# First batch of a cross-attention and mixture-of-experts kernel sent to its experts through DRAM, its output projection moved into units 10 to 15

## The chip, the cores and the metric

The kernel runs on one core of a Trainium2 chip. A core has five engines that run side by side: TensorE (PE, matrix products into PSUM), VectorE (DVE), ScalarE (ACT), GpSimd (POOL), and SyncE (SP), which here only issues DMAs. They wait for one another through semaphores that the program names. The metric is the device time of one execution in microseconds (us); lower is better.

## The reference, cut to what matters

Two batches of 512 tokens with 256 values each. A cross-attention with 16 heads over 1,024 context rows comes first, then a feed-forward layer in which each token goes to one of 8 experts, and an expert takes at most 128 tokens.

```python
x = x + attention(layernorm(x), ctx) @ Wo + bo      # 16 heads of 64, scores clipped to +-11
xn = layernorm(x).reshape(1024, 256)
logits = xn @ wg                                    # [1024, 8]
idx = argmax(softmax(logits)); mask = one_hot(idx, 8)
locations = cumsum(mask, axis=0) - mask             # a token's rank within its expert
mask = mask * (locations < 128)                     # later tokens get nothing
gate = sum(softmax(logits) * mask)
out = gate * (xn @ W[idx].T + b[idx])               # zero for tokens left out
x = x + out
```

A token's rank in its expert counts the tokens before it in both batches, so all of batch 0 is ranked before batch 1.

## The kernel before, in words

The order of work is written out by hand for each engine, and semaphores tie the engines together. `N` is 512 (the tokens of one batch), `PART` 128, `NT` 8 tiles of 128 tokens, `NTB` 4 tiles of one batch.

**Attention.** The work is 16 units (`UNITS`): unit u is one pair of heads (`PAIRS` is 8) of batch u // 8. A unit has 8 chunks of 128 context rows, numbered c = 8u + j, in four steps `jj` of two chunks. For each chunk TensorE makes the scores (`score`, L980), ScalarE takes the exponential (`exp_scores`, L467) into one of `P_SLOTS` = 6 slots of `probs`, VectorE clips it (`clip`, L685) and adds it into the sums (`add_to_sums`, L696), and TensorE weighs the values (`weigh_values`, L993). Scores run two chunks ahead: step jj issues the scores of chunks 8u+2jj+2 and +3, and the odd steps weigh four chunks. Between these, TensorE projects the next unit's queries and keys and the next group's values (`project_q`, `project_k`, `project_v`). Unit 14 has no values left to project, and unit 15 has no projection at all.

**Keys.** `rope_terms` (L654, L655, VectorE) makes two terms of a half of the next unit's keys; `add_swapped` (L350, GpSimd) adds one to the other with rows exchanged, by four accumulating DMAs a half; then `high_k` (L448, ScalarE) and `low_k` (L659, VectorE) split the result into a high and a low part. `score` waits for the second half at chunk 8u+4:

```python
if j == ST // 2:
    pe.wait_ge(k_split, HALVES * u + 2)
```

**Sums.** After a unit, `sum_probs` (L1002, TensorE) folds the sums, `copy_den` (L460, ScalarE) copies them, `turn_sums` and `spread_sums` (SP) carry them through DRAM with `invert_sums` (L671, VectorE) between, and `norm_heads` (L677, VectorE) writes the unit's heads to `attn_T`. Each of these functions stands in its engine's list at one place, and an engine works its list in order.

**Tail.** In unit 14 SP loads `wo_sb` (1 MB, L302) and `W_nat` (2 MB, L303). In steps 0 and 2 of unit 15 TensorE projects two tiles of batch 0 each (`wo_whole`, L1029). After the last unit: `turn_W` (L1014) transposes the experts' weights, ScalarE and VectorE split them (`high_W`, `low_W`), `wo_part` (L1036) projects batch 1's tiles without the last pair of heads, `turn_x1` (L1097), `gate_logits` (L1106) and `ranks` (L1134) make the gating, `wo_last` (L1044) adds the last pair. Then `experts(t)` (L1124) multiplies each of the 8 tiles by all 8 experts (24 matmuls of 512 columns a tile), and `add_experts(t)` (L831, L836, L839, VectorE) weighs the 8 results with a gate that is zero for all but one. `experts_bias` (L1148) makes the bias, and SP stores the tiles.

## Time and profile before

| | |
|---|---|
| median of 3 runs | 495.24 us (495.11 to 497.58) |
| the profiled execution's own time | 496.77 us |
| its span in the profile | 494.7 us |
| TensorE busy | 457.2 us, 92% of the span |
| VectorE busy | 408.5 us, 83% |
| ScalarE busy | 238.7 us, 48% |
| GpSimd busy | 145.5 us, 29% |
| mean granted TensorE clock | 0.976 of full |

The span is the time from the first to the last instruction of the profiled execution; some 2 us lie around it. Busy time counts overlapping instructions once. In the chain of waits, each piece of time is given to the instruction that the end hung on.

### The profile page before, as it was taken

The numbers are of one execution on the slowest core, as the hardware profiler recorded it, in microseconds if no ns is written. First come the engines' busy times: TensorE is split into PE (matmuls) and PEld (weight loads), VectorE is DVE, ScalarE is ACT, GpSimd is POOL, SyncE is SP. The second block draws the span as 40 slices with busy tenths as digits, with TensorE's granted clock in tenths as the row PEclk, the third lists the DMA queues.
The fourth block names the chain that finished last, engine by engine and source line by source line (L and its number), as shares of the span: only waits on it lengthen the run. The fifth ranks groups of instructions, "written<-read, shape, count | busy, mean of one in ns | idle before, by whom it ended". The sixth has DMA issues, their size and how long they took to land.

```text
span 494.7 us, 7075 instructions
## 1 busy us (share of the span) xinstructions
PE 457.2 (92%) x2540; PEld 293.7 (59%) x2540; DVE 408.5 (83%) x678; ACT 238.7 (48%) x320; POOL 145.5 (29%) x174
## 2 busy tenths in 40 slices
PE   0367699999999999999999999999998999999997
PEld 0357456565555656555555656555554656988875
DVE  5988988888888888998888889888878665778876
ACT  1556645556555755555555655565554442612000
POOL 4668822240513223150522223151422200000000
PEclk9869599999999999999999999999999999999999
DMA  8814023221603242251415225140412810000011
GB/s 194 247 39 44 1 22 86 23 49 18 129 6 60 36 95 43 23 117 12 66 15 116 43 23 112 17 62 7 63 34 31 253 46 22 23 0 1 2 42 42
DMA packets 36274, 28.00 MB, mean 57 GB/s; under 512 B 16745, under 2 KB 30065, under 8 KB 36241
## 3 DMA queue, kind: packets, MB, share of 16 engines
q0 software_dynamic: 6320, 8.53, 15.3%
q1 hardware_dynamic: 29920, 19.03, 13.5%
q8 instruction: 20, 0.33, 0.3%
q14 instruction: 14, 0.11, 0.1%
HBM read 17.98 MB, written 1.11 MB: 39 GB/s over the span
## 4 chain that ended last, share of the span: by engine, by line
PE 81%; DVE 6%; POOL 3%; DMA 3%; SPq 2%; issue 2%; ACT 2%; DVEq 0%
PE psum L993 22%; PE psum L980 18%; PE psum L941 9%; PE psum L1124 9%; PE psum L964 7%; PE psum L922 5%; PE psum L1002 3%; DMA k_rot<-k_sin 3%; PE psum L1036 2%; PE psum L1029 1%; SPq L282 1%; POOL ctxT_l L343 1%; DVE probs L685 1%; DMA wqk_raw<-in_L_xattn_Wkv_dram 1%; DVE rs_b L572 1%
## 5 line engine op out<-in xcount | busy, mean ns | idle before, releaser
L350 POOL DMA_DIRECT2D k_rot<-k_sin x128 | 110.9, 1465 | 234.1 <-DVE k_rot L655 234.1
L467 ACT ACTIVATE probs<-psum 128x1024 f32<-128x1024 f32 x128 | 126.0, 1024 | 25.5 <-PE psum L980 25.5
L696 DVE TENSOR_TENSOR psum_acc<-psum_acc,probs 128x1024 f32<-128x1024 f32 x96 | 117.4, 1223 | 2.3
L993 PE MATMUL psum<-probs,v_sb 128*64 128x512 f32 x512 | 116.9, 598 | 0.0
L685 DVE TENSOR_SCALAR probs<-probs 128x1024 f32<-128x1024 f32 x128 | 87.6, 695 | 31.8 <-ACT probs L467 31.8
L993 PEld LDWEIGHTS psum<-probs,v_sb 128*64 128x64 f32 x512 | 33.9, 136 | 66.3 <-issue 60.6
L980 PE MATMUL psum<-q_hi,k_hi 64*128 64x512 f32 x256 | 58.3, 452 | 2.1 <-DVE k_lo L659 1.2
L980 PE MATMUL psum<-q_lo,k_hi 64*128 64x512 f32 x256 | 51.3, 397 | 0.0
L980 PE MATMUL psum<-q_hi,k_lo 64*128 64x512 f32 x256 | 51.3, 397 | 0.0
L980 PEld LDWEIGHTS psum<-q_hi,k_hi 64*128 64x128 f32 x256 | 24.4, 187 | 39.4 <-issue 30.5
L964 PE MATMUL psum<-wv_h,ctxT_h 128*128 128x256 f32 x128 | 36.5, 285 | 0.0
L964 PE MATMUL psum<-wv_h,ctxT_l 128*128 128x256 f32 x128 | 36.2, 283 | 0.0
L964 PE MATMUL psum<-wv_l,ctxT_h 128*128 128x256 f32 x128 | 36.2, 283 | 0.0
L460 ACT COPY den_sb<-psum 128x512 f32<-128x512 f32 x16 | 9.4, 587 | 48.3 <-PE psum L1002 48.3
L454 ACT COPY o_raw<-psum 128x512 f32<-128x512 f32 x16 | 9.4, 587 | 41.5 <-PE psum L993 41.5
L941 PE MATMUL psum<-ctxT_h,wqk_h 128*128 128x512 f32 x64 | 29.4, 459 | 0.0
L654 DVE TENSOR_TENSOR k_sin<-psum,sinT 128x512 f32<-128x512 f32 x32 | 22.0, 687 | 8.7 <-PE psum L941 8.7
L448 ACT CAST k_hi<-k_rot 128x512 fp32r<-128x512 f32 x32 | 19.8, 618 | 17.9 <-DMA k_rot<-k_sin 17.9
L980 PEld LDWEIGHTS psum<-q_hi,k_lo 64*128 64x128 f32 x256 | 24.6, 189 | 5.9
L659 DVE TENSOR_TENSOR k_lo<-k_rot,k_hi 128x512 fp32r<-128x512 f32 x32 | 21.8, 684 | 7.5 <-ACT k_hi L448 7.5
L435 ACT COPY v_sb<-psum 128x512 f32<-128x512 f32 x32 | 18.8, 587 | 18.8 <-PE psum L964 18.7
L980 PEld LDWEIGHTS psum<-q_lo,k_hi 64*128 64x128 f32 x256 | 24.7, 190 | 2.9
(139 smaller groups left out, 746.6 us busy)
## 6 DMA issues: line engine op xcount, KB each, us to landing
k_rot<-k_sin POOLq DMA_DIRECT2D x128, 64.0 KB, 3.6
rden_b<-rden_scratch SPq DMA_DIRECT2D x32, 128.0 KB, 3.1
attn_T<-in_ctx_dram SPq DMA_DIRECT2D x4, 512.0 KB, 6.7
wqk_raw<-in_L_xattn_Wq_dram SPq DMA_DIRECT2D x8, 256.0 KB, 3.4
wqk_raw<-in_L_xattn_Wkv_dram SPq DMA_DIRECT2D x8, 256.0 KB, 3.9
wv_raw<-in_L_xattn_Wkv_dram SPq DMA_DIRECT2D x8, 256.0 KB, 4.0
W_nat<-in_L_ffn_W_dram SPq DMA_DIRECT2D x1, 2048.0 KB, 13.0
x_sb<-in_x_dram SPq DMA_DIRECT2D x2, 512.0 KB, 5.0
```

The costliest lines, as they stand in the source:

```text
L350: pool.dma_start(k_rot[to, half, :], k_sin[of, half, :], accum_op=ALU.add).then_inc(k_swapped[half], 16)
L467: nc.scalar.activation(probs[:, c % P_SLOTS, :, :], scores[c % 2], ACT.Exp, scale=SCALE).then_inc(exp_done, 1)
L654: nc.vector.tensor_tensor(k_sin[:, half, :], bank, sinT[:, cols], ALU.mult).then_inc(k_terms, 1)
L659: nc.vector.tensor_tensor(k_lo[:, w % 2, keys_of(half)], k_rot[:, half, :], k_hi[:, w % 2, keys_of(half)].bitcast(FP32), ALU.subtract).the ...
L685: nc.vector.tensor_scalar(chunk(c), chunk(c), E_MIN, E_MAX, ALU.max, ALU.min).then_inc(clipped, 1)
L696: nc.vector.tensor_tensor(psum_acc[:, u % 2, :], prev, chunk(c), ALU.add).then_inc(summed, 1)
L922: last = nc.tensor.matmul(q_bank(w), w_, a, start=(n == 0), stop=(n == len(terms) - 1))
L941: last = nc.tensor.matmul(k_bank(w, half), w_, a, start=(n == 0), stop=(n == len(terms) - 1))
L964: last = nc.tensor.matmul(bank[:, t * GW:(t + 1) * GW], a, w_, start=(n == 0), stop=(n == len(terms) - 1))
L980: last = nc.tensor.matmul(scores[j % 2][:, h, :], k_[head_rows(h), u % 2, keys], q_[head_rows(h), u % 2, :], start=(n == 0), stop=(n == le ...
L993: last = nc.tensor.matmul(o_ps[head_rows(h), :], v_sb[:, u // 2 % 2, j, at + h * DHEAD:at + (h + 1) * DHEAD], probs[:, c % P_SLOTS, h, :], ...
L1124: last = nc.tensor.matmul(psum[:, ep, :], a, w_.rearrange("p e f -> p (e f)"), start=(n == 0), stop=(n == len(terms) - 1))
```

## The change

It does six things.

1. The output projection of batch 0 leaves unit 15: `wo_first(t)` does one tile in step 2 of each of units 10 to 13, into the bank of the sums (`den_ps`). `add_first` adds it to `x_sb` and takes its statistics in step 3; `first_var` and `normalise_first` follow in unit 14, `turn_first`, `copy_x1T0`, `gate_logits(0)` and `choose(0)` in unit 15. `Wo` is loaded in unit 8 in four DMAs, into the space of batch 0's queries.
2. Batch 0 goes to its experts by rows. `choose_slots` (VectorE, 12 small instructions) works out each token's row; GpSimd writes the 512 normalised tokens to `sent_rows` in DRAM by four indirect DMAs; SP loads 8 x 128 rows back, 1 MB; `turn_sent` transposes them (16 transposes), `high_rows` and `low_rows` split them, `weigh_sent` multiplies each expert's 128 rows by that expert alone (48 matmuls of 256 columns), `make_rows` adds the bias, SP stores 1 MB to `made_rows`, GpSimd fetches each token's row by four indirect DMAs, and `finish_first` weighs it and adds it. This takes the place of `experts(0)` to `experts(3)`, their bias, and `add_experts(0)` to `(3)`.
3. `sent_rows` is filled with zeros in unit 1 by a DMA of 1 MB that GpSimd issues.
4. `P_SLOTS` goes from 6 to 4, to make room.
5. `W_nat` moves to another space, and the biases are loaded behind it, spread over the partitions: two DMAs of 512 KB. Together with `W_nat` these are 3 MB, as before with `wo_sb`.
6. ScalarE's square root for batch 0 moves to step 1 of unit 14.

The diff, cut to its core:

```diff
-        P_SLOTS = 6
+        P_SLOTS = 4
...
+        SPARE = E * CAP
+        sent_rows = nc.dram_tensor("sent_rows", [SPARE + N, DIM], FP32, kind="Internal").ap()
+        made_rows = nc.dram_tensor("made_rows", [SPARE, DIM], FP32, kind="Internal").ap()
...
+        FIRST_WO = PAIRS + 2
...
+                if u == PAIRS:
+
+                    sp.wait_ge(q_done, PAIRS)
+                    for h in range(2):
+                        for k in range(KT):
+                            r = 4 * h + 2 * k
+                            sp.dma_start(late[h][:, k, 0:N].rearrange("p (r n) -> p r n", n=DIM),
+                                         Wo_v[:, r:r + 2, :]).then_inc(wo_loaded, 16)
                 if w == LAST:
 
                     sp.wait_ge(q_done, UNITS)
                     sp.wait_ge(k_done, HALVES * UNITS)
-                    sp.dma_start(wo_sb[:, :, :], Wo_v).then_inc(tail_loaded, 16)
+                    sp.wait_ge(v_done, V_PIECES * GROUPS)
                     sp.dma_start(W_nat[:, :, :], W_v).then_inc(W_loaded, 16)
+                    for h in range(2):
+                        sp.dma_start(late[h][:, :, N:2 * N],
+                                     b[4 * h:4 * h + 4, :].rearrange("(o k e) n -> o k (e n)", o=1, k=KT)
+                                     .broadcast_to([PART, KT, 2 * DIM])).then_inc(biases_loaded, 16)
...
+            sp.wait_ge(rows_sent, 16 * NTB)
+            sp.dma_start(rows[:, :, :], sent_rows[0:SPARE, :].rearrange("(e p) n -> p e n", p=PART)).then_inc(rows_loaded, 16)
+            sp.wait_ge(rows_made, E // 2)
+            sp.dma_start(made_rows.rearrange("(e p) n -> p e n", p=PART), made[:, :, :]).then_inc(rows_stored, 16)
...
+                if w == 2:
+                    pool.wait_ge(zeros_made, 1)
+                    pool.dma_start(sent_rows[0:SPARE, :].rearrange("(e p) n -> p e n", p=PART),
+                                   zeros[:, :].unsqueeze(1).broadcast_to([PART, E, DIM])).then_inc(rows_zeroed, 16)
+
+            pool.wait_ge(rows_zeroed, 16)
+            pool.wait_ge(slots_made, 1)
+            for t in range(NTB):
+                pool.indirect_dma_start(sent_rows, bass.IndirectOffsetOnAxis(ap=to_slot[:, t:t + 1], axis=0),
+                                        x_1n0[:, t, :], None).then_inc(rows_sent, 16)
+
+            pool.wait_ge(rows_stored, 16)
+            for t in range(NTB):
+                pool.indirect_dma_start(got[:, t, :], None, made_rows,
+                                        bass.IndirectOffsetOnAxis(ap=from_slot[:, t:t + 1], axis=0)).then_inc(rows_got, 16)
...
+                    if jj == 1 and u == LAST - 1:
+                        inverse_roots(5, slice(0, NTB))
+                    if jj == 1 and u == LAST:
+                        copy_x1T0()
...
+            exp_logits(0)
+            for g in range(E):
                 high_W(g)
-            roots_x1(0)
-            copy_x1T(0)
-            for g in range(E // 2, E):
-                high_W(g)
-            exp_logits(0)
-            roots_x1(1)
-            copy_weightT(0)
-            copy_x1T(1)
+            for g in range(4):
+                high_rows(g)
...
+                    if jj == 3 and 0 <= u - FIRST_WO < NTB:
+                        add_first(u - FIRST_WO)
+                    if jj == 0 and u == LAST - 1:
+                        first_var()
+                    if jj == 2 and u == LAST - 1:
+                        normalise_first()
+                    if jj == 3 and u == LAST:
+                        choose(0)
...
+            def choose_slots():
+
+                ts, _ = slices(0)
+                dve.wait_ge(consts_made, 6)
+                ranks = psum[:, 5, 0:NTB * E].rearrange("p (t e) -> p t e", e=E)
+                then(nc.vector.tensor_copy(spare[:, :], spare_i[:, :]))
+                dve.wait_ge(ranks_done, 1)
+                nc.vector.scalar_tensor_tensor(out=keep[:, :, :], in0=ranks, scalar=float(CAP), in1=mask[:, ts, :],
+                                               op0=ALU.is_lt, op1=ALU.mult)
+                then(nc.vector.tensor_tensor(slot_e[:, :, :], ranks, slot0_of[:, :].unsqueeze(1).broadcast_to([PART, NTB, E]),
+                                             ALU.add))
+                nc.vector.reduce_sum(kept[:, :], keep[:, :, :], AX.X)
+                then(nc.vector.tensor_tensor(slot_e[:, :, :], slot_e[:, :, :], keep[:, :, :], ALU.mult))
+                nc.vector.tensor_tensor(gate_kept[:, :], gate[:, ts], kept[:, :], ALU.mult)
+                nc.vector.tensor_tensor(slot_any[:, :], spare[:, :], kept[:, :], ALU.mult)
+                then(nc.vector.reduce_sum(slot[:, :], slot_e[:, :, :], AX.X))
+                nc.vector.tensor_copy(from_slot[:, :], slot[:, :])
+                then(nc.vector.tensor_tensor(slot_any[:, :], spare[:, :], slot_any[:, :], ALU.subtract))
+                then(nc.vector.tensor_tensor(slot_any[:, :], slot_any[:, :], slot[:, :], ALU.add))
+                nc.vector.tensor_copy(to_slot[:, :], slot_any[:, :]).then_inc(slots_made, 1)
...
+            def make_rows(ep):
+
+                dve.wait_ge(biases_loaded, 32)
+                dve.wait_ge(rows_weighed, ep + 1)
+                nc.vector.tensor_tensor(made[:, 2 * ep:2 * ep + 2, :].rearrange("p e n -> p (e n)"), psum[:, ep, :], bias_pair(ep),
+                                        ALU.add).then_inc(rows_made, 1)
+
+            def finish_first():
+                for t in range(NTB):
+                    dve.wait_ge(rows_got, 16 * NTB)
+                    nc.vector.scalar_tensor_tensor(out=acc[:, t, :], in0=got[:, t, :], scalar=gate_kept[:, t:t + 1],
+                                                   in1=x_sb[:, t, :], op0=ALU.mult, op1=ALU.add).then_inc(tile_made, 1)
...
+            choose_slots()
+            for g in range(4):
+                low_W(g)
             invert_sums(LAST)
-            x1_normalise(0)
-            for g in range(E // 2):
-                low_W(g)
-            for n in range(2):
-                add_part(NTB + n)
-            for g in range(E // 2, E):
+            for t in range(NTB, NTB + 2):
+                add_part(t)
+            for g in range(4, E):
                 low_W(g)
             norm_heads(LAST)
-            low_x1T(0)
-            for n in range(2, NTB):
-                add_part(NTB + n)
-            choose(0)
-            weigh_tokens(0)
-            x1_stats(1)
-            x1_normalise(1)
-            add_experts(0)
-            add_experts(1)
+            for g in range(4):
+                low_rows(g)
+            for t in range(NTB + 2, NT):
+                add_part(t)
+            x1_stats()
+            for ep in range(2):
+                make_rows(ep)
+            x1_normalise()
+            for ep in range(2, E // 2):
+                make_rows(ep)
+            low_x1T()
             choose(1)
-            add_experts(2)
-            weigh_tokens(1)
-            low_x1T(1)
-            add_experts(3)
-            for t in range(NTB):
-                add_bias(t)
+            weigh_tokens()
             add_experts(NTB)
+            add_experts(NTB + 1)
+            finish_first()
             add_bias(NTB)
-            for t in range(NTB + 1, NT):
-                add_experts(t, with_bias=True)
+            add_bias(NTB + 1)
+            add_experts(NTB + 2, with_bias=True)
+            add_experts(NTB + 3, with_bias=True)
...
+                if FIRST_WO <= u:
+
+                    pe.wait_ge(x10_made, min(u - FIRST_WO + 1, NTB))
...
+            def wo_first(t):
+
+                pe.wait_ge(wo_loaded, 64)
                 pe.wait_ge(heads_normed, PAIRS)
+                pe.wait_ge(den_copied, FIRST_WO + t)
+                for r in range(PAIRS):
+                    last = nc.tensor.matmul(den_ps[:, 0:DIM], attn_T[:, r, t * PART:(t + 1) * PART], wo_pair(r),
+                                            start=(r == 0), stop=(r == PAIRS - 1))
+                last.then_inc(wo_first_done, 1)
...
+            def turn_sent(g):
+
+                k, h = divmod(g, 2)
+                pe.wait_ge(rows_loaded, 16)
+                pe.wait_ge(W_low, E)
+                for n in range(4):
+                    last = nc.tensor.transpose(psum[:, g, n * PART:(n + 1) * PART], rows[:, 4 * h + n, k * PART:(k + 1) * PART],
+                                               ident[:, :])
+                last.then_inc(rows_turned, 1)
+
+            def weigh_sent(ep):
+                pe.wait_ge(rows_low, 4)
+                for e in (2 * ep, 2 * ep + 1):
+                    cols = slice(e * CAP, (e + 1) * CAP)
+                    terms = [(a[:, k, cols], w_[:, k, e, :]) for k in range(KT) for a, w_ in
+                             ((rowsT_h, WT_h), (rowsT_h, WT_l), (rowsT_l, WT_h))]
+                    for n, (a, w_) in enumerate(terms):
+                        last = nc.tensor.matmul(psum[:, ep, e % 2 * DIM:(e % 2 + 1) * DIM], a, w_,
+                                                start=(n == 0), stop=(n == len(terms) - 1))
+                last.then_inc(rows_weighed, 1)
...
-                    if jj % 2 == 0 and w == UNITS:
-                        wo_whole(jj)
-                        wo_whole(jj + 1)
+                    if jj == 2 and 0 <= u - FIRST_WO < NTB:
+                        wo_first(u - FIRST_WO)
+                    if jj == 0 and w == UNITS:
+                        turn_first()
+                    if jj == 2 and w == UNITS:
+                        gate_logits(0)
...
+            ranks(0)
+            for g in range(4):
                 turn_W(g)
             pe.wait_ge(o_copied, UNITS)
             pe.wait_ge(den_copied, UNITS)
             wo_part(NTB)
             wo_part(NTB + 1)
-            turn_x1(0)
-            for g in range(E // 2, E):
+            for g in range(4, E):
                 turn_W(g)
-            for n in range(2, NTB):
-                wo_part(NTB + n)
-            gate_logits(0)
+            for g in range(4):
+                turn_sent(g)
+            wo_part(NTB + 2)
+            wo_part(NTB + 3)
             wo_last()
-            ranks(0)
-            experts(0, range(E // 4))
-            turn_weights(0)
-            experts(0, range(E // 4, E // 2))
-            experts_bias(0)
-            turn_x1(1)
-            experts(1)
+            for ep in range(E // 2):
+                weigh_sent(ep)
+            turn_x1()
             gate_logits(1)
-            experts(2)
+            experts(NTB)
             ranks(1)
-            experts(3)
-            turn_weights(1)
-            experts(4)
-            experts_bias(1)
-            for t in range(5, NT):
-                experts(t)
-
-
+            experts(NTB + 1)
+            turn_weights()
+            experts(NTB + 2)
+            experts_bias()
+            experts(NTB + 3)
```

TensorE, step 0 of unit 15, between the scores of chunks 122, 123 and those of chunk 124 (`L980` and `L1131` are `score`). Before:

```order
L980 MATMUL psum<-q_hi,k_hi 128x512 x2
L980 MATMUL psum<-q_lo,k_hi 128x512 x2
L980 MATMUL psum<-q_hi,k_lo 128x512 x2
L1029 MATMUL psum<-wo_sb,attn_T 128x256 x16
L980 MATMUL psum<-q_hi,k_hi 128x512 x2
L980 MATMUL psum<-q_lo,k_hi 128x512 x2
L980 MATMUL psum<-q_hi,k_lo 128x512 x2
```

After:

```order
L1131 MATMUL psum<-q_hi,k_hi 128x512 x2
L1131 MATMUL psum<-q_lo,k_hi 128x512 x2
L1131 MATMUL psum<-q_hi,k_lo 128x512 x2
L1189 MATMUL psum<-ident,x_1n_56 128x128 x8
L1131 MATMUL psum<-q_hi,k_hi 128x512 x2
L1131 MATMUL psum<-q_lo,k_hi 128x512 x2
L1131 MATMUL psum<-q_hi,k_lo 128x512 x2
```

Two tiles of the projection (16 matmuls) leave this place, and eight transposes of batch 0's tokens stand there.

TensorE, from the last sums of unit 15 on. Before:

```order
L1002 MATMUL psum<-psum_acc,ones 64x512 x2
L1014 MATMUL psum<-ident,W_nat 128x128 x16
L1036 MATMUL psum<-wo_sb,attn_T 128x256 x14
L1097 MATMUL psum<-ident,x_1n 128x128 x8
L1014 MATMUL psum<-ident,W_nat 128x128 x16
L1036 MATMUL psum<-wo_sb,attn_T 128x256 x14
L1106 MATMUL psum<-wg_sb,x_1T 128x8 x8
L1044 MATMUL psum<-wo_sb,attn_T 128x256 x4
```

After, behind the sums and `ranks(0)` (`L1168` is `turn_W`, `L1196` `wo_part`, `L1241` `turn_sent`, `L1204` `wo_last`):

```order
L1168 MATMUL psum<-ident,W_nat 128x128 x16
L1196 MATMUL psum<-late_54,attn_T 128x256 x4
L1196 MATMUL psum<-late_55,attn_T 128x256 x3
L1196 MATMUL psum<-late_54,attn_T 128x256 x4
L1196 MATMUL psum<-late_55,attn_T 128x256 x3
L1168 MATMUL psum<-ident,W_nat 128x128 x16
L1241 MATMUL psum<-ident,rows 128x128 x16
L1196 MATMUL psum<-late_54,attn_T 128x256 x4
L1196 MATMUL psum<-late_55,attn_T 128x256 x3
L1196 MATMUL psum<-late_54,attn_T 128x256 x4
L1196 MATMUL psum<-late_55,attn_T 128x256 x3
L1204 MATMUL psum<-late_55,attn_T 128x256 x4
```

The transposes of the returned rows stand ahead of the second half of `wo_part`, which stands ahead of everything else.

VectorE after the last unit, from the end of `choose(0)` (`L833`, `L834`) on (`L766` is `norm_heads(14)`, `L900` to `L914` are `choose_slots`):

```order
L833 TENSOR_REDUCE esum<-expd 128x4
L834 RECIPROCAL gate<-esum 128x4
L766 TENSOR_TENSOR attn_T<-o_raw,rden_b 128x512
L900 CAST spare<-spare_i 128x4
L902 SCALAR_TENSOR_TENSOR keep<-psum,mask 128x32
L904 TENSOR_TENSOR slot_e<-psum,slot_of 128x32
L906 TENSOR_REDUCE kept<-keep 128x4
L907 TENSOR_TENSOR slot_e<-slot_e,keep 128x32
L908 TENSOR_TENSOR gate_kept<-gate,kept 128x4
L909 TENSOR_TENSOR slot_any<-spare,kept 128x4
L910 TENSOR_REDUCE slot<-slot_e 128x4
L911 CAST from_slot<-slot 128x4
```

The work on the slots is new, and it stands behind the norm of unit 14's heads.

## Rows read from the trace of the kernel before

**Rows 1.** Busy time by stage: start:end, length, engines with instructions, clock, DMA share, GB/s.
```profile
200.00:250.00 50.00, 49.93 (x286) 28.17 (x284) 44.01 (x57) 27.48 (x36) 14.32 (x17) 1.00 0.31 51
418.00:491.00 73.00, 73.00 (x400) 60.73 (x396) 56.11 (x159) 16.08 (x28) 0.00 (x0) 1.00 0.05 17
```

**Rows 2.** Chain that ended last, unit 15: start us, us, what.
```profile
390.61 7.18 DMA k_rot<-k_sin
...
398.46 0.70 DVE k_lo L659
...
406.92 7.10 PE psum L1029 x32
```

**Rows 3.** DMA issues: whole page, then 388 to 400 us (count, size, us to landing).
```profile
W_nat<-in_L_ffn_W_dram SPq DMA_DIRECT2D x1, 2048.0 KB, 13.0
...
k_rot<-k_sin POOLq DMA_DIRECT2D x4, 64.0 KB, 7.1
```

**Rows 4.** Timeline, a steady half unit: start, us, engine, instruction [idle before <- releaser].
```profile
276.39 1.94 ACT L467 ACTIVATE probs<-psum 128x1024 f32<-128x1024 f32 x2 [0.31 <-PE psum L980]
276.97 3.65 PE L993 MATMUL psum<-probs,v_sb 128*64 128x512 f32 x16
282.61 0.69 DVE L685 TENSOR_SCALAR probs<-probs 128x1024 f32<-128x1024 f32 x1 [1.11 <-ACT probs L467]
```

**Rows 5.** Timeline of ScalarE, unit 14 and the tail.
```profile
381.26 0.59 ACT L460 COPY den_sb<-psum 128x512 f32<-128x512 f32 x1 [3.20 <-PE psum L1002]
...
421.16 1.28 ACT L387 ACT_TABLE_LOAD   x1
...
447.44 1.08 ACT L533 COPY x_1T<-psum 128x512 f32<-128x512 f32 x2 [3.84 <-PE psum L1097]
```

**Rows 6.** Timeline of VectorE, end of unit 15 and the tail.
```profile
411.38 0.20 DVE L671 RECIPROCAL rden_t<-den_t 128x8 f32<-128x8 f32 x1
416.55 0.69 DVE L677 TENSOR_TENSOR attn_T<-o_raw,rden_b 128x512 f32<-128x512 f32 x1 [4.98 <-DMA rden_b<-rden_scratch]
...
437.02 0.18 DVE L795 TENSOR_REDUCE lmax<-logit 128x4 f32<-128x32 f32 x1
...
439.42 1.42 DVE L766 TENSOR_TENSOR x<-psum,x_sb 128x256 f32<-128x256 f32 x4
...
445.47 0.48 DVE L836 SCALAR_TENSOR_TENSOR acc<-psum,weight,x 128x256 f32<-128x256 f32 x1
```

**Rows 7.** Chain that ended last, in order of time: a value piece, then the tail.
```profile
274.03 1.43 PE psum L964 x12
...
418.46 1.90 PE psum L1014 x16
420.36 6.04 PE psum L1036 x28
...
436.75 1.83 PE psum L1044 x8
...
444.89 1.92 PE psum L1148 x8
...
455.00 5.60 PE psum L1124 x24
```

**Rows 8.** DMA issues of the whole page: a store of 512 KB.
```profile
out_dram<-acc SPq DMA_DIRECT2D x1, 512.0 KB, 3.0
```

**Rows 9.** GpSimd's time for a DMA (ns min/median/max), and that DMA to landing (us).
```profile
L350 POOL DMA_DIRECT2D k_rot<-k_sin x128: 765/1560/2835, 39.4 to 390.6; - x128
...
DMA to landing us min/median/max: 2.4/3.6/7.2
...
L330 POOL DMA_DIRECT2D bo_b<-in_L_xattn_bo_dram x1: 567/567/567, 4.8 to 4.8; - x1
```

**Rows 10.** TensorE early on: an idle time, then a stretch (busy, clock, DMA share, GB/s).
```profile
52.49 1.97 PE L897 MATMUL psum<-ident,probs 128*128 128x128 f32 x8 [5.62 <-DVE probs L590]
...
58.00:62.00 4.00, 3.83 (x14) 0.50 0.00 0
```

348 lines of the change are left out of this document (203 added, 145 removed).

## The prediction

> **What bounds the kernel now.** I read the busy time by stage first. From 200 to 250 us TensorE is busy for 49.93 of 50 us, and in the tail from 418 to 491 us for all 73 [rows 1]. So a matmul added in either stretch costs its full time, and one taken away gives its full time, unless a wait opens. I then read the chain of waits around unit 15, because the change takes work out of it. Here TensorE is covered, not free: the exchange of the last half of the keys hung on its DMA for 7.18 us, VectorE made the low part at 398.46, and the scores of chunk 124 could start at about 399.2; until then TensorE did two tiles of `wo_whole` [rows 2]. That DMA landed after 7.1 us, where 3.6 is the median [rows 3, 9], since 3 MB for the tail were on their way (the last 2 MB took 13.0). I call 399.2 the moment K. From K to the end are 95.5 us: 92.0 with TensorE full, 3.5 of last additions and a store.
>
> **The change, part by part**, against the span of 494.7 us.
>
> *Projection of batch 0.* Two tiles took 7.10 us in unit 15 [rows 2], so 3.55 a tile. Units 10 to 13 get one each, on a full TensorE: **+14.2**. `add_first` there is VectorE work of under 1 us a unit beside 3.55 more of TensorE's, so it costs nothing. Out of unit 15 go 14.2 us, but they aren't equal. The 7.1 of step 2 lie behind K and are given back: **-7.1**. The 7.1 of step 0 lay in front of K, as cover. K hangs on keys, DMA and the same 3 MB (issued at the same point of unit 14), so with that cover gone TensorE idles about 6 us (0.9 of it goes to `turn_first`): **0**. Bounds: if the exchange lands after 3.6 instead of 7.1 us, K is 3.5 earlier.
>
> *Square root in unit 14.* It needs two table loads on ScalarE, to and fro, of 1.28 us [rows 5], and 0.2 of work. The idle time before `copy_den` there is 3.20 us, of which the later exponentials (next paragraph) take 1.6. What is left over delays the exponential of chunk 118, with it the key halves and K: **+1.1**, bounds 0 and 2.6.
>
> *Four slots.* The exponential of chunk c now needs the slot of c-4. In the steady half unit ScalarE began the pair at 276.39, while the weighing began at 276.97 [rows 4]. It now starts behind the first weighed chunk, near 278.2, and VectorE's clips slip by up to 1.2 us. VectorE idled 1.11 us before its next clip [rows 4] and catches up; the next scores, at 280.6, need an exponential that ends at 279.3. **0**, upper bound 3 over 16 units.
>
> *Zeros.* GpSimd issues 1,024 rows of 1 KB; 128 such rows took 0.57 us [rows 9], so at most 4.6, in a pause of GpSimd of 3.3 us and ahead of keys that are due some 4 us after they land. **0**, upper bound 3. If that cover fails, the excess is paid once.
>
> *Work in the tail.* Gone are four tiles of experts at 5.60 (-22.4), the bias for them (-1.9) and, moved ahead of K into the idle time, eight transposes, half of a 1.90 piece (-0.9). Added are 16 transposes (+1.9) and 48 matmuls of 256 columns, four times the 1.43 of 12 such [rows 7] (+5.7). `gate_logits(0)` only moves. **-17.6**.
>
> *New waits in the tail.* Times are from K. (a) Without `wo_whole`, TensorE ends the sums at 14.0 (four score chunks 3.2, eight weighed 7.2, two sums 1.8, logits 1.8), ranks and the first `turn_W` at 16.2. `wo_part` needs unit 14's heads. VectorE's chain of clips and sums isn't shortened: its reciprocal ran at 411.38 and the norm, 4.98 of DMA later, at 416.55 [rows 6], done at 18.0. Wait 1.8. (b) `choose_slots` stands behind that norm. Twelve small instructions at 0.2 (0.18 each and a hand-over [rows 6]) end at 20.4. The indirect DMA isn't in this trace. I take the nearest DMA that GpSimd issues, the key exchange: 1.56 us median each, 3.6 to landing [rows 9]. Three issues and a landing are 8.3, so the rows lie in DRAM at 28.7. Loading 1 MB back: 512 KB stored in 3.0 [rows 8] bounds it at 6.0, 3 MB in 13 us [rows 3] at 4.3; I take 4.7: 33.4. TensorE, with `wo_part` 6.04 and `turn_W` 1.90 [rows 7], is at 25.9 and can go no further, as everything else is queued behind `turn_sent`. Wait **7.5**, the largest of all. Cheap end (765 ns, 2.4, 4.3): 3.5. Dear end (2835 ns, 7.2, 6.0): 16.2. (c) `wo_last` waits for two additions: 0.8. (d) Between `wo_last` and batch 1's experts, VectorE needs 6.05 (439.42 to 445.47 [rows 6]) for sums, statistics and norm, ScalarE 2.1 for copies (twice the 1.08 of [rows 5]), and two `make_rows` cut in; TensorE has 8.3 of work under it. Wait 1.6. (e) The weights of batch 1 now come right before `experts(5)`, and the bias right before `experts(7)`; each time TensorE waits for small instructions and two additions of 0.4: 1.4 and 1.4. Sum **+14.5**. The way back (store 4.7, fetch 8.3) ends at about 64.6, and `finish_first` is reached at 67.9, so it is hidden with 3.3 to spare.
>
> *Clock.* An idle time of 5.62 us was followed by TensorE at half its granted clock, 1.2 instead of 2.4 GHz, still so from 58 to 62 us [rows 10]. The change makes two idle times of 6 and 7.5 us. Some 4 us at half speed lose 2 each, and neither stretch behind has slack enough: **+4.0**, bounds 0 and 8.
>
> Sum: 14.2 - 7.1 + 1.1 - 17.6 + 14.5 + 4.0 = **+9.1 us**, a span of 503.8. The profiled execution took 496.77 us around its span of 494.7 and is 1.5 above the median; on the median of 495.24 the sum gives **504.3 us**. So the tail loses 17.6 of matmuls, and the cover in unit 15 and the trip through DRAM eat more than that.
>
> A page of the Trainium skill, "DMA: Bandwidth & Descriptors", section on the anatomy of a DMA on the GpSimd path, gives about 2.0 us plus bytes over 436 KB per us. By it a scatter of 128 KB would land in 2.3, not 3.6, and the sum would be 1.3 lower; this trace's 64 KB took 2.4 at best [rows 9], so I stay with the median.
>
> **The rivals.** What a measurement of this kernel can tell from no change is about 0.5%, 2.5 us: 492.8 to 497.7.
>
> *Faster: the transfers are at their cheap ends.* Place: the two DMA waits, at K and before `turn_sent`. The biases are fewer, larger pieces than `Wo`, so the exchange could land in 3.6 (-3.5, and then the idle time is 3 us and the clock may hold, -2), the rows are back 4.0 earlier (and its clock holds, -2), and the table loads fit (-1.1): 504.3 - 12.6 = 491.7. It decides once 11.5 of these 12.6 come true. For it speaks that small DMAs here do land in 2.4; against it, all must be so at once. Chance 0.14.
>
> *No change: the trip is hidden.* If the rows are back by 25.9, within 5.5 us of the slots, (b) and its clock loss go: 494.8. Against it: a 512 KB store alone takes 3.0. Chance 0.12.
>
> *Slower, less: the clock stays full* through both idle times: 500.3. Against it stands [rows 10]. Chance 0.16.
>
> *Slower, more: indirect DMAs at the dear end.* They have to read an index for each row, and GpSimd's DMAs took up to 2835 ns [rows 9]. The way out costs 8.7 more, the way back 8.7 less 3.3: 518. Chance 0.12. The page "SBUF — State Buffer" of the Trainium skill speaks for it, in its warning that VectorE blocks DMA: in some modes VectorE locks GpSimd out of the port through which it writes descriptors. [...]
>
> **How the numbers follow.** My forecast has 0.46, with its own range of 499 to 510. Faster by over 0.5%: 0.14. Within 0.5%: 0.12. Slower: 0.46 + 0.16 + 0.12 = 0.74. The range of 8 in 10 leaves out most of the cheap case below 492.5 and the far part of the dear one above 515.
>
> **What the profile of the changed kernel would show.** Right: units 10 to 13 longer by 3.5 us each, the others as long as before; TensorE idle some 6 us before the scores of chunk 124, with the key exchange as the releaser; idle some 7.5 us before `turn_sent`, with the load of `rows` as the releaser; half clock behind both; `experts` for four tiles only, 22 us; no wait at `finish_first`. Wrong: units 2 to 9 longer (then the slots or the zeros cost), TensorE going straight on to `turn_sent`, or VectorE waiting for `got`.

## The result and the profile after

| | before | after |
|---|---|---|
| median, us | 495.94 (495.11 to 497.58, 4 runs) | 507.79 (506.61 to 508.18, 4 runs) |
| ratio after to before | | 1.0231 [1.0196, 1.0266] |
| span of the profiled execution, us | 494.7 | 504.8 |
| mean granted clock | 0.976 | 0.959 |
| first `sum_probs` starts at, us | 93.23 | 91.95 |
| K, the scores of chunk 124 start, us | 399.21 | 411.62 |
| from the first `sum_probs` to K | 305.98 | 319.67 |
| from K to the end | 95.5 | 93.2 |

The change makes the kernel 2.3% slower. The span differs by 10.1: 13.7 more up to K, 2.3 less behind it, and a prologue that was 1.3 shorter in this execution. Its length scatters by itself: across the profiled executions of this study the first `sum_probs` starts anywhere from 91.95 to 96.26, with nearly all that they change behind it. So I compare spans counted from the first `sum_probs` ("aligned", each from one profiled execution): before 401.47, after 412.85, a difference of **11.4**, close to the 11.85 of the medians.

The timeline of TensorE after, `sum_probs` of units 9, 10, 13 and 14 (start us, us, engine, line, operation):

```profile
290.62 1.03 PE L1156 MATMUL psum<-psum_acc,ones 128*64 128x512 f32 x4
316.18 1.03 PE L1156 MATMUL psum<-psum_acc,ones 128*64 128x512 f32 x4
...
392.96 1.03 PE L1156 MATMUL psum<-psum_acc,ones 128*64 128x512 f32 x4
419.13 1.02 PE L1156 MATMUL psum<-psum_acc,ones 128*64 128x512 f32 x4
```

From unit 9 to 10 it is 25.56 us, and from 10 to 13 three times 25.6. Units 1 to 9 took 22.07 each, as before. So four units are 3.5 longer and the others are untouched, slots and zeros included.

TensorE's waits from unit 14 on, after (timeline; in brackets the idle time just before, and what ended it). Before, TensorE had no idle time from 418 to 491 us [rows 1]:

```profile
398.35 0.50 PE L1131 MATMUL psum<-q_hi,k_hi 64*128 64x512 f32 x2 [1.17 <-DVE k_lo L748]
...
411.62 0.80 PE L1131 MATMUL psum<-q_hi,k_hi 64*128 64x512 f32 x2 [5.42 <-DVE k_lo L748]
...
431.87 6.28 PE L1196 MATMUL psum<-late,attn_T 128*128 128x256 f32 x28 [1.67 <-DVE attn_T L766]
...
446.42 3.67 PE L1241 MATMUL psum<-ident,rows 128*128 128x128 f32 x16 [6.52 <-DMA rows<-sent_rows]
...
457.59 1.97 PE L1204 MATMUL psum<-late,attn_T 128*128 128x256 f32 x8 [0.94 <-DVE x_sb L918]
...
467.54 1.92 PE L1220 MATMUL psum<-wg_sb,x_1T 128*128 128x8 f32 x16 [0.82 <-ACT x_1T L620]
...
477.26 0.47 PE L1270 MATMUL psum<-WT_h,x_1Th 128*128 128x512 f32 x1 [1.58 <-DVE acc_odd L987]
...
493.95 0.47 PE L1270 MATMUL psum<-WT_h,x_1Th 128*128 128x512 f32 x1 [1.52 <-DVE acc_odd L987]
```

Six waits behind K make 13.1 us together: norm 1.67, the trip through DRAM 6.52, additions 0.94, copies of `x_1T` 0.82, weights 1.58, bias 1.52. In front of K, where the 5.42 is, stood two tiles of `wo_whole` before, as long as the 7.10 of [rows 2], and a wait of 0.73.

Two pieces of the chain of waits after, at K and through the trip (start us, us, what):

```profile
404.73 5.47 DMA k_rot<-k_sin
...
433.54 1.14 issue
434.68 1.08 POOL sent_rows L457
...
438.67 2.55 DMA sent_rows<-x_1n,to_slot
441.24 5.13 DMA rows<-sent_rows
```

The key exchange landed after 5.47, not 7.18 [rows 2]. The slots were ready at 433.50, 21.9 behind K, where the prediction had 20.4. GpSimd then took 1.14 before its first indirect DMA, 1.08 for it and 0.97 to 1.02 for the others, 1.3 from one start to the next; the last landed 2.55 after its start, and the load of 1 MB took 5.13. In all that is 12.9 from the slots to the rows, where the prediction had 13.0 from [rows 3, 8, 9].

Busy time of stretches after (start:end, length, PE, PEld, DVE, ACT, POOL busy, granted clock, DMA share, GB/s), one behind each of the two long waits and two behind each of the last two:

```profile
411.60:414.50 2.90, 2.88 (x14) 1.85 (x14) 2.87 (x4) 0.00 (x0) 0.00 (x0) 0.50 0.17 60
446.40:450.00 3.60, 3.58 (x17) 3.58 (x18) 1.49 (x3) 1.75 (x3) 0.00 (x0) 0.50 0.00 0
477.00:480.00 3.00, 2.74 (x9) 2.22 (x10) 2.93 (x9) 0.00 (x0) 0.00 (x0) 0.72 0.16 44
480.00:484.00 4.00, 4.00 (x16) 3.17 (x15) 2.45 (x6) 0.00 (x0) 0.00 (x0) 0.79 0.02 4
494.00:497.00 3.00, 3.00 (x10) 2.43 (x11) 2.93 (x9) 0.00 (x0) 0.00 (x0) 0.73 0.02 7
497.00:501.00 4.00, 4.00 (x15) 3.09 (x14) 2.62 (x6) 0.00 (x0) 0.00 (x0) 0.78 0.10 33
```

The granted clock is half (1.2 of 2.4 GHz) from 411.6 to 414.5 and from 446.4 to 450, as expected, but it also dropped (each such drop is called a fall from here on) in the stretches from 477 to 484 and from 494 to 501, behind waits of only 1.58 and 1.52 us.

### The profile page after: what moved, and what is told of

Read it like the earlier page. It is cut to its first block and busy times, and to the rows that moved or that the text cites. A ratio compares the mean times of both kernels' runs of the same rounds, so it can differ in the third digit from the quotient of the medians.

```text
span 504.8 us, 6980 instructions
## 1 busy us (share of the span) xinstructions
PE 447.8 (89%) x2496; PEld 285.5 (57%) x2496; DVE 402.0 (80%) x658; ACT 239.0 (47%) x321; POOL 155.7 (31%) x193
## 5 line engine op out<-in xcount | busy, mean ns | idle before, releaser
L417 POOL DMA_DIRECT2D k_rot<-k_sin x128 | 109.4, 1371 | 247.6 <-DVE k_rot L744 247.6
L774 DVE TENSOR_SCALAR probs<-probs 128x1024 f32<-128x1024 f32 x128 | 89.6, 703 | 44.3 <-ACT probs L549 44.3
L1144 PE MATMUL psum<-probs,v_sb 128*64 128x512 f32 x512 | 118.1, 603 | 0.0
L1131 PE MATMUL psum<-q_hi,k_hi 64*128 64x512 f32 x256 | 58.6, 454 | 8.5 <-DVE k_lo L748 7.1
L1131 PE MATMUL psum<-q_hi,k_lo 64*128 64x512 f32 x256 | 51.9, 401 | 0.0
L1131 PE MATMUL psum<-q_lo,k_hi 64*128 64x512 f32 x256 | 51.8, 400 | 0.0
L1131 PEld LDWEIGHTS psum<-q_hi,k_hi 64*128 64x128 f32 x256 | 24.6, 188 | 46.4 <-issue 18.6
L517 ACT COPY v_sb<-psum 128x512 f32<-128x512 f32 x32 | 18.8, 587 | 22.6 <-PE psum L1115 22.5
L1131 PEld LDWEIGHTS psum<-q_hi,k_lo 64*128 64x128 f32 x256 | 24.9, 191 | 5.9
L1131 PEld LDWEIGHTS psum<-q_lo,k_hi 64*128 64x128 f32 x256 | 24.9, 191 | 2.9
L1115 PEld LDWEIGHTS psum<-wv_h,ctxT_h 128*128 128x128 f32 x128 | 24.8, 194 | 1.2
L1092 PE MATMUL psum<-ctxT_h,wqk_l 128*128 128x512 f32 x64 | 25.5, 398 | 0.0
L1115 PEld LDWEIGHTS psum<-wv_l,ctxT_h 128*128 128x128 f32 x128 | 24.8, 194 | 1.2
```

What stands on the lines that cost most here:

```text
L417: pool.dma_start(k_rot[to, half, :], k_sin[of, half, :], accum_op=ALU.add).then_inc(k_swapped[half], 16)
L517: nc.scalar.copy(v_sb[:, group % 2, 2 * p:2 * p + 2, :], v_bank(group, p).rearrange("p (t n) -> p t n", t=2)).then_inc(v_copied, 1)
L774: nc.vector.tensor_scalar(chunk(c), chunk(c), E_MIN, E_MAX, ALU.max, ALU.min).then_inc(clipped, 1)
L1092: last = nc.tensor.matmul(k_bank(w, half), w_, a, start=(n == 0), stop=(n == len(terms) - 1))
L1115: last = nc.tensor.matmul(bank[:, t * GW:(t + 1) * GW], a, w_, start=(n == 0), stop=(n == len(terms) - 1))
L1131: last = nc.tensor.matmul(scores[j % 2][:, h, :], k_[head_rows(h), u % 2, keys], q_[head_rows(h), u % 2, :], start=(n == 0), stop=(n == le ...
```

## The experiments

Each aligned span is that of one execution, and the stretch behind K scatters by itself. After, e3, e6 and e7 have the same code up to there, and yet it takes them 7.51, 7.81, 7.91 and 6.46 us from K to the `sum_probs` that follows it, all behind an idle time of 5.4 to 6.1 with a fall behind it. An aligned difference of about 1 us between single executions is no effect yet; for changes behind that point I also give the time from this `sum_probs` to the end ("behind the sums"), which was 85.67 in after.

**Slots alone (e1).** The kernel before with four slots for the probabilities:

```diff
-        P_SLOTS = 6
+        P_SLOTS = 4
```

> The kernel before with 4 slots of exponentials in place of 6, and nothing else. Theory (the slot waits are caught up within each half unit): units of 22.07 us as before, the time within 0.3% of the kernel before, 494 to 498 us. Rival (the exponentials that now wait for the weighed values stretch each unit by 0.1 to 0.3 us, and the change hides it elsewhere): 497.5 to 501 us and units longer than 22.1.

Measured: 496.99 against 496.79, ratio 1.0009 [0.9986, 1.0031]. Its timeline of TensorE, `sum_probs` of two units:

```profile
313.44 1.03 PE L1002 MATMUL psum<-psum_acc,ones 128*64 128x512 f32 x4
335.50 1.03 PE L1002 MATMUL psum<-psum_acc,ones 128*64 128x512 f32 x4
```

They start 22.06 us apart. The slots cost nothing; their term of 0 stands.

**The projection cut to one pair (e4).** Each `wo_first` does one of its eight head pairs:

```diff
-                for r in range(PAIRS):
+                for r in range(1):
```

> The changed kernel with the projection of batch 0 cut to one pair of heads of eight, in units 10 to 13; it leaves out seven eighths of that product. Theory (these units are bound by TensorE, so its work counts in full there): each of the four units shorter by 3.1 us, back to about 22.5, and 12.4 us less in all, about 495.4. Rival (part of the 3.5 us a unit is waits that the moved work brings, such as the bank of the sums or the norm of the tokens): the units keep 1 us or more above 22.5.

The matmul that is left starts and ends its sum by itself (`start=True, stop=True`), so seven eighths of the product are missing. Measured: 497.34 (one run) against 496.79. Aligned it is 12.5 less than after. Its timeline, `sum_probs` of units 10 and 11:

```profile
316.23 1.03 PE L1156 MATMUL psum<-psum_acc,ones 128*64 128x512 f32 x4
338.89 1.03 PE L1156 MATMUL psum<-psum_acc,ones 128*64 128x512 f32 x4
```

They are 22.66 apart, and units 10 to 13 take 22.5 to 22.7: of the 3.5 a unit some 0.5 is left. So the 14 us are TensorE's time for the projection and nothing else, and what `wo_first` brings with it (additions, more sharing of PSUM) is free.

**Filling unit 15 (e2).** Twelve matmuls whose results are overwritten, before `turn_first`, where `wo_whole` stood:

```diff
+                for n in range(12):
+                    nc.tensor.matmul(piece_of_tail(0)[:, 0:DIM], attn_T[:, n % PAIRS, 0:PART], wo_pair(n % PAIRS),
+                                     start=True, stop=True)
                 for k in range(KT):
                     for t in range(NTB):
                         pe.wait_ge(x10n_made, t + 1)
```

> The changed kernel with 12 more matmuls of the projection's shape (5.4 us of work, their result is overwritten) in step 0 of unit 15, ahead of the transposes of batch 0. Theory (TensorE idles there for the key exchange, and the idle time lowers its clock, which then costs 2.5 us): added work makes it faster; the idle time of 5.42 us goes, the clock stays full behind it, 2 to 2.7 us less than the changed kernel, about 505.3 us. Rival 1 (the stretch hangs on TensorE after all): 5.4 us more, 513. Rival 2 (the clock doesn't matter since VectorE's chain bounds unit 15): no difference, 507.8.

Measured: 506.98, ratio 1.0200 [1.0162, 1.0238], aligned 1.4 less than after. Its timeline of TensorE (L1187 is the filling), and the busy time of two stretches:

```profile
407.16 5.45 PE L1187 MATMUL psum<-late,attn_T 128*128 128x256 f32 x24
...
414.04 0.51 PE L1131 MATMUL psum<-q_hi,k_hi 64*128 64x512 f32 x2 [0.56 <-DVE k_lo L748]
...
432.79 7.97 PE L1199 MATMUL psum<-late,attn_T 128*128 128x256 f32 x28 [2.57 <-DVE attn_T L766]
```

```profile
411.00:414.50 3.50, 2.94 (x20) 2.43 (x20) 1.21 (x2) 0.62 (x1) 0.00 (x0) 1.00 0.28 73
433.00:437.00 4.00, 4.00 (x12) 3.23 (x12) 3.72 (x15) 0.00 (x0) 1.11 (x2) 0.60 0.01 2
```

The idle time is 0.56 instead of 5.42, the clock stays full, and from the sums of unit 13 to those of unit 14 it is 24.10 us instead of 26.17. So the fall at K comes from the idle time. But `wo_part` now waits 2.57 instead of 1.67 (the load of `rden_b` took 3.83, not 2.93, and why isn't shown), and behind that wait the clock falls instead (0.60): 7.97 for the 14 matmuls (28 records), not 6.28. Together that is 2.6, more than the 2.1 won at K. But the wait for the returned rows is then 1.3 shorter (5.26) and the slow stretch behind it 0.7, and 1.4 is left, in one execution. The medians differ by less: the ratios to before, 1.0200 and 1.0231, overlap in their intervals.

**The last 3 MB loaded later (e5).** The loads for the tail stand behind the wait for the last key exchange, and `spread_sums(u - 1)`, which came behind them in SP's list, now comes ahead of them:

```diff
+                    sp.wait_ge(k_swapped[1], 64 * UNITS)
```

> The changed kernel with the 3 MB for the tail (experts' weights, biases) loaded behind the last key exchange in place of ahead of it. Theory (the exchange is held up by those loads): its last DMA lands 3.4 us after issue, as the median, in place of 5.5 to 7, and the scores of chunk 124 start 2 to 3 us earlier; the idle time ahead of them is 3 us, which may still lower the clock. Rival (the exchange takes its time by itself, from VectorE's terms and the four issues of GpSimd): the idle time stays above 5 us.

Measured: 505.75 (one run), aligned 2.2 less. The last DMA of the exchange lands after 3.91 us, where it was 5.47 in after. Its timeline of TensorE:

```profile
411.43 0.50 PE L1132 MATMUL psum<-q_hi,k_hi 64*128 64x512 f32 x2 [3.88 <-DVE k_lo L749]
```

Clear of the loads, the idle time at K is 3.88 instead of 5.42, and K comes 1.6 earlier, but it does not go: what is left are the issues, the landing itself and the split of the keys on two engines. The trip's wait is 0.5 longer for it (7.04), since TensorE is there sooner.

**The sent rows turned later (e3).** `turn_sent` behind both `wo_part` of the second half instead of ahead of them, and on VectorE `low_rows` behind `add_part`:

```diff
-            for g in range(4):
-                turn_sent(g)
             wo_part(NTB + 2)
             wo_part(NTB + 3)
+            for g in range(4):
+                turn_sent(g)
```

> The changed kernel with the transposes of the returned rows placed behind the projections of the last two tiles, which don't need them (6.0 us of work). Theory (everything queued behind those transposes waits for the trip through DRAM): the wait of 6.5 us falls to about 0.5, the clock stays full there (2.3 us), together 8 to 9 us less than the changed kernel, about 499 us. Rival (the trip isn't the bound of the tail, a chain of VectorE or ScalarE behind it is): under 3 us less, 505 or more, and the wait turns up at the experts of batch 1.

Measured: 500.82, ratio 1.0082 [1.0053, 1.0111], aligned **7.3 less** than after. Behind the sums it is 8.3 less (77.41), inside the 8 to 9 that I expected; K came 0.7 later in this execution, and the fall there was 0.3 dearer. Its timeline, and three stretches of busy time:

```profile
415.18 0.80 PE L1131 MATMUL psum<-q_hi,k_hi 64*128 64x512 f32 x2 [6.13 <-DVE k_lo L748]
...
450.83 1.97 PE L1241 MATMUL psum<-ident,rows 128*128 128x128 f32 x16 [1.07 <-DMA rows<-sent_rows]
...
491.19 0.47 PE L1270 MATMUL psum<-WT_h,x_1Th 128*128 128x512 f32 x1 [1.52 <-DVE acc_odd L987]
```

```profile
459.00:463.00 4.00, 3.33 (x23) 2.43 (x21) 3.53 (x12) 1.07 (x3) 0.00 (x0) 1.00 0.00 0
463.00:468.00 5.00, 4.85 (x24) 4.26 (x25) 2.89 (x11) 2.55 (x5) 0.60 (x1) 0.74 0.62 210
492.00:496.00 4.00, 4.00 (x19) 3.34 (x18) 3.93 (x11) 0.00 (x0) 0.00 (x0) 1.00 0.10 33
```

The wait for the rows is 1.07 instead of 6.52 and `turn_sent` takes 1.97 instead of 3.67. This one position in TensorE's queue was the largest single loss: the 6.2 us of `wo_part` had been queued behind a wait that they don't need. The clock again falls further on (0.74 from 463 to 468), behind the logits, where after kept it. In return it stayed full behind the wait of 1.52, where after lost it.

**Filling the trip (e7).** Fourteen overwritten matmuls before `turn_sent`, the order left as in after. They wait for the slots, which are ready before TensorE gets there:

```diff
+            pe.wait_ge(slots_made, 1)
+            for n in range(14):
+                nc.tensor.matmul(psum[:, 4, 0:DIM], attn_T[:, n % PAIRS, 0:PART], wo_pair(n % PAIRS), start=True, stop=True)
             for g in range(4):
                 turn_sent(g)
```

> The changed kernel with 14 overwritten matmuls (6.3 us of work) ahead of the transposes of the returned rows, so that TensorE doesn't idle while the rows travel. Theory (the wait of 6.5 us costs itself and then 2.3 us of half clock): the rows come at the same time, the clock stays full, the transposes take 1.9 us in place of 3.7 and the two projections 6.0 in place of 6.6. Rival (those transposes are slow by themselves): they stay at 3.7 us and the time rises by what the filling doesn't fit in.

Measured: 506.41 (one run), aligned 1.0 less, but only 0.2 less behind the sums (85.51): the rest of the 1.0 is a cheaper fall at K, which the filling can't have caused. Its timeline (L1344 is the filling, L1196 `wo_part`) and three stretches:

```profile
439.71 6.21 PE L1344 MATMUL psum<-late,attn_T 128*128 128x256 f32 x28
446.91 1.97 PE L1241 MATMUL psum<-ident,rows 128*128 128x128 f32 x16 [0.99 <-DMA rows<-sent_rows]
448.71 6.21 PE L1196 MATMUL psum<-late,attn_T 128*128 128x256 f32 x28
...
465.81 2.50 PE L1220 MATMUL psum<-wg_sb,x_1T 128*128 128x8 f32 x16 [0.82 <-ACT x_1T L620]
...
478.75 0.47 PE L1270 MATMUL psum<-WT_h,x_1Th 128*128 128x512 f32 x1 [1.58 <-DVE acc_odd L987]
```

```profile
446.00:450.00 4.00, 3.09 (x22) 2.95 (x23) 1.78 (x3) 2.38 (x5) 0.00 (x0) 1.00 0.06 18
469.00:474.00 5.00, 5.00 (x13) 3.86 (x13) 1.02 (x6) 0.23 (x1) 3.00 (x4) 0.52 0.26 77
480.00:484.00 4.00, 4.00 (x19) 3.34 (x18) 3.92 (x10) 0.00 (x0) 0.00 (x0) 1.00 0.00 0
```

`turn_sent` and `wo_part` run at full clock, and the fall comes at the logits and `experts(4)` (0.52 from 469 to 474). Keeping the clock up at one place moved the fall to the next short gap, where it cost 3.2 us (2.50 for 1.92 and 8.36 for 5.71). Behind the wait of 1.58, at 478.75, the clock then stayed full, unlike in after.

**Ranks and weights earlier (e6).** `ranks(1)` in the middle of `experts(4)`, the weights turned before `experts(5)`, the bias before `experts(6)`:

```diff
-            experts(NTB)
-            ranks(1)
-            experts(NTB + 1)
-            turn_weights()
-            experts(NTB + 2)
-            experts_bias()
+            experts(NTB, lambda: ranks(1))
+            turn_weights()
+            experts(NTB + 1)
+            experts_bias()
+            experts(NTB + 2)
```

> The changed kernel with batch 1's ranks in the middle of its first tile of experts, and the turned weights and the bias ahead of the second and third tile. Theory (each of two waits of 1.6 us also brings 1.75 us of half clock): both waits and both slow tiles of 7.35 us go back to 5.5, 6 to 6.7 us less than the changed kernel, about 501.4. Rival 1 (the clock falls there for another reason, such as the stretch before): only 3 us less, 504.8, and the slow tiles stay. Rival 2 (VectorE is the bound of the last four tiles): under 2 us less.

Measured: 502.73, ratio 1.0119 [1.0092, 1.0146], aligned **5.5 less** (6.2 behind the sums, 79.48). Two stretches of its busy time:

```profile
475.00:480.00 5.00, 5.00 (x49) 4.04 (x48) 3.86 (x11) 0.58 (x1) 3.63 (x4) 1.00 0.28 79
490.00:495.00 5.00, 5.00 (x24) 4.14 (x23) 3.87 (x10) 0.00 (x0) 0.00 (x0) 1.00 0.29 96
```

Both waits are gone, and so are both falls: TensorE is full and at full clock. The waits were 3.1 and the slow tiles behind them lost 3.5; of these 6.6, 5.5 came. Of the difference 0.7 is the scatter at and behind K and 0.3 a longer wait for the trip (6.86).

**All moves together (e8)**: filled unit 15, late loads, sent rows later, ranks and weights earlier.

> The changed kernel with the four moves together: filling in unit 15, the 3 MB behind the key exchange, returned rows behind the projections, weights and bias of batch 1 early. Theory (the costs of the change are these waits and the half clock behind each, and they add up): 7 + 2 + 2 + 6.5 = 17.5 us less than the changed kernel, about 490 us, which is 1% faster than the kernel before. Rival (waits replace one another, as the idle times move downstream): 10 us less or smaller, 498 or more, no faster than before.

Measured: 493.93 against 496.6, ratio 0.9941 [0.9920, 0.9962]: faster than before, though not the 17.5 us below after that I expected (13.7 aligned). One fall was left, at 462 to 470, behind the logits. Three more kernels asked what filling is worth. The first (e9) adds this to e8:

```diff
             turn_x1()
+            for n in range(8):
+                nc.tensor.matmul(psum[:, 4, 0:DIM], attn_T[:, n % PAIRS, 0:PART], wo_pair(n % PAIRS), start=True, stop=True)
             gate_logits(1)
```

> All four moves of e8_all_moves, and eight matmuls of 256 columns, whose results are overwritten, between turn_x1 and gate_logits(1). Theory (the one clock fall left in e8, granted 0.62 and 0.52 at 462 to 470, comes from the stretch of idle and tiny matmuls before gate_logits): the idle of 0.82 goes, gate_logits takes about 1.2 us in place of 2.35 and the first twelve matmuls of experts(4) about 3.0 in place of 5.3; 1.0 us of added matmuls replace 0.8 of idle, so about 3 us less than e8, some 491 us. Rival (the fall is only moved on, as in e7_fill_sent): the clock falls at the next short stretch (ranks or turn_weights), and the time is that of e8 within 1 us.

The second (e10) takes out the twelve in unit 15 and has no filling at all; the third (e11) has the eight alone.

> The moves of e8_all_moves without the twelve filling matmuls before turn_first. Theory (filling unit 15 was worth 1.4 us aligned in e2, because most came back as a slow wo_part): with the late loads' shorter idle of 3.9 us here, 1 to 2 us more than e8, some 495.5 us. Rival (twelve fillers cost 5.4 us against an idle of 3.9, so they push the chunk back by as much as the clock gives): within 0.5 us of e8.

> e10_moves_no_fill with the eight overwritten matmuls between turn_x1 and gate_logits(1). If both fillers act by themselves: e10 less about 3 us. If a fall that is kept out here only comes later: e10 within 1 us.

| the three moves, and filling | us (6 runs; 12 for the first row) | ratio to before | aligned |
|---|---|---|---|
| unit 15 | 493.93 | 0.9941 [0.9920, 0.9962] | 399.1 |
| unit 15 and logits | 493.88 | 0.9935 [0.9913, 0.9956] | 397.9 |
| none | **492.11** | **0.9911 [0.9888, 0.9934]** | 398.6 |
| logits | 493.69 | 0.9927 [0.9902, 0.9952] | 399.6 |

With both fillings the clock is full everywhere from K on. Timeline (L1357 is the eight that fill), then busy time of a stretch:

```profile
458.02 3.62 PE L1357 MATMUL psum<-late,attn_T 128*128 128x256 f32 x16
461.47 1.85 PE L1224 MATMUL psum<-wg_sb,x_1T 128*128 128x8 f32 x16
```

```profile
462.00:466.00 4.00, 4.00 (x24) 3.33 (x24) 1.58 (x9) 0.23 (x1) 2.13 (x3) 1.00 0.25 80
```

With none it falls three times, at K, at `wo_part` and behind the logits:

```profile
410.31 0.79 PE L1132 MATMUL psum<-q_hi,k_hi 64*128 64x512 f32 x2 [3.90 <-DVE k_lo L749]
...
430.63 7.96 PE L1197 MATMUL psum<-late,attn_T 128*128 128x256 f32 x28 [2.73 <-DVE attn_T L767]
```

```profile
412.00:416.00 4.00, 4.00 (x20) 1.44 (x20) 2.26 (x3) 1.49 (x2) 0.00 (x0) 0.81 1.08 364
430.00:434.00 4.00, 3.37 (x8) 2.77 (x9) 3.79 (x17) 0.00 (x0) 0.57 (x1) 0.58 0.01 2
...
462.00:466.00 4.00, 4.00 (x36) 2.96 (x35) 0.61 (x4) 0.00 (x0) 2.66 (x3) 0.66 0.20 52
```

And yet no filling gains time. I had priced the eight matmuls at 1.0 us; they took 3.62, as twelve of them had taken 5.45 in e2. For that they save 0.82 of idle time and a fall that costs 1.5 in the version with none and 3.0 in e8 (`gate_logits` and the first half of `experts(4)`). The theory on where the last fall comes from held; the expected 3 us did not come, because the cure costs what the fall costs. The intervals of the four versions overlap. The one without filling is the simplest and has the lowest median: **0.9% faster than before**. Its gain over after, 14.2 aligned, is about the sum of its three moves measured singly (2.2 + 7.3 + 5.5 = 15.0).

## Why the prediction was right

Forecast 504.3, measured 507.79: slower, by the mechanism named, and 3.5 more than said. Of this, 2.3 is the aligned sum; the median of before came out 0.7 higher than the one I started from, and the medians differ by 0.5 more than the aligned spans. Step by step, in us:

| step | predicted | measured |
|---|---|---|
| projection in units 10 to 13 | +14.2 | +14.1 |
| slots, zeros | 0 | 0 (units as long as before; slots tried alone) |
| step 0 (cover lost), square root: rest of the way to K | +1.1 | -0.4 |
| `wo_whole` of step 2, work in the tail | -24.7 | -24.8 in pieces at full clock |
| waits behind K | +14.5 | +13.1 in named waits |
| clock | +4.0 | +8.2 in tiles read beside their fast twins |
| last additions and store; not placed | 0 | 0 (3.5 in both); +1.2 |
| sum, aligned | +9.1 | +11.4 |

*Work.* Behind K went `wo_whole` 7.1, four tiles of experts 22.4, their bias 1.9, eight transposes 0.9 and the turned weights 0.35, which the prediction left out. In came `turn_sent` 1.9 (at full clock) and `weigh_sent` 5.9.

*To K.* The cover went as predicted: 5.42 of idle time in its place. The timeline before, at the same two places (unit 14, then K), and ScalarE after:

```profile
384.55 0.50 PE L980 MATMUL psum<-q_hi,k_hi 64*128 64x512 f32 x2 [0.15 <-DVE k_lo L659]
...
399.21 0.50 PE L980 MATMUL psum<-q_hi,k_hi 64*128 64x512 f32 x2 [0.73 <-DVE k_lo L659]
```

```profile
394.64 1.28 ACT L549 ACT_TABLE_LOAD   x1
```

The square root's table loads stand right before the exponential and the `high_k` that the scores at 398.35 hung on; the wait there was 1.17, where before had 0.15, and e1, with four slots alone, 0.16. So this part of the +1.1 came. But the exchange's last DMA landed 1.7 sooner than before, and the way to K is 0.4 shorter instead of 1.1 longer. That the other loads beside it did this is likely, not shown; that loads beside it delay it, the late loads show: with none, K is 1.6 earlier.

*Waits.* Predicted 1.8, 7.5, 0.8, 1.6, 1.4, 1.4; measured 1.67, 6.52, 0.94, 0.82, 1.58, 1.52. The trip's wait was shorter than its parts promised because TensorE came later, 28.3 behind K where I had 25.9, as its scores and weighing ran at half clock; the slots came later too, but only by 1.5. The parts: twelve small instructions 1.8 (I had 2.4), indirect DMAs 1.3 apart (1.56), 2.55 to landing (3.6), but 1.14 before the first and a load of 5.13 (4.7), which offset each other. A page of the Trainium skill, "DMA: Bandwidth & Descriptors", section on the anatomy of a DMA on the GpSimd path, gives 2.3 for the landing by its figures; the trace's 2.55 is nearer to that than to my 3.6. The Trainium skill's page "SBUF — State Buffer", section on who interferes with whom, ties the port lock to VectorE's two-port modes and to instructions with two operands in SBUF. `low_W` reads one of its operands from PSUM, so by the page no lock was due here, and the trace agrees: an issue took 1.08 while VectorE ran `low_W`, 1.02 and 0.97 while it mostly idled, and 0.97 again beside `add_part` and `low_W`. What the lock costs where it is due, no run here shows. So the rival of dear indirect DMAs has nothing for it in this trace. The rival of the hidden trip falls too, in this order of the queue; with `turn_sent` later it nearly comes true.

*The way back* was hidden as predicted. The `got` issues start at 471.81, and `finish_first` ran at 486.02 with no idle time before it.

*Clock: the mis-sized term.* I counted two falls of 2 us and found four. From the scores of chunk 124 to `sum_probs` it is 7.51 (411.62 to 419.13), at full clock in e2 5.08: 2.4. At the trip `turn_sent` took 3.67 and `wo_part` 6.76, in e7 1.97 and 6.21: 2.3. `experts(5)` and `experts(7)` took 7.35 and 7.34 for 5.60 [rows 7]: 1.75 each. The second pair stands behind waits that the prediction priced at 1.4 each, rightly, and it took for granted, without a row for it, that only the long idle times slow the clock. e6 takes both waits out and both falls go. With these +4.2 and +1.2 that I can't place singly, the aligned sum is off by only 2.3 because the way to K (-1.5) and the waits (-1.4) were dearer in the prediction. So the mechanism was right, and that the sum came out this near is in part luck. The +1.2 is TensorE's time behind K: it is busy for 76.6, where 92.0 less 24.8 plus 8.2 is 75.4. About 0.5 of it is `turn_x1`, whose eight transposes took 1.58 where they had taken 1.09.

*What stays open.* Where exactly a fall comes. The same 0.82 of idle time before the same logits was followed by a fall in e3, e7, e8 and e10, and by none in after, e2, e4, e5 and e6, where TensorE had run slow some 15 to 21 us earlier. The wait of 1.58 was followed by a fall in five of the six executions that have it (not in e7), and the wait of 1.52 in five of six too (not in e3). So the length of the idle time alone does not decide it. I can say that keeping the clock full at one place made it fall at a later one three times (e2, e3, e7), and not what decides it. The zeros were not tried alone; that they cost nothing rests on units 2 to 9 being as long as before.

## What to carry to other kernels

Work taken off TensorE gives nothing back until the waits that it covered are priced: here 24.8 us of matmuls, net, left the stretch behind K, 13 us of waits and 8 of lower clock came, and of the 14.1 spent in units 10 to 13 only 2.3 were won there. When a round trip (through DRAM, or over the small instructions of a gate) has to be waited for, look first at what is queued behind the wait on the in-order engine: moving the waiting step behind work that doesn't need it was worth 7.3 us here, and starting the small instructions earlier, under matmuls, 5.5. Filling the gap with overwritten matmuls gave nothing that the runs can tell from no change: the fall came at a later gap, or the filling took as long as what it saved. A wait of 1.5 us on TensorE may cost twice its length; it did in ten of twelve cases.

## What the runs showed of the hardware

- The granted clock fell behind idle times of 1.58 and 1.52 us, which followed 26 matmuls of 8 columns in bf16 and the bias's four matmuls of 8 rows, as well as behind 5.42 and 6.52. Each of these falls cost 1.7 to 2.4 us. In other kernels of the study a fall cost 1.4 to 3.2, and the same 1.58 (e7) and 1.52 (e3) had none behind them.
- An indirect DMA of 128 rows of 1 KB holds GpSimd for 0.95 to 1.08 us, 1.3 from one to the next, less than the 1.37 that a key exchange of 64 KB holds it on average in the same trace; the last scatter landed after 2.55, 2.60 in e2 and 2.90 in e5.
- The last DMA of a key exchange, 64 KB within SBUF, landed after 3.91 us with no load of the tail beside it (e5), and after 5.47 and 7.18 beside the 3 MB of after and of before.
- The first indirect DMA starts 1.14 us behind the instruction that it waits for.
- The length of the prologue scatters by up to 4.3 us between the profiled executions, more than most effects here; spans are better compared from the first instruction behind it. The stretch from K to the next `sum_probs`, behind a fall, scatters by up to 1.5 more.
